# One four-chunk stage from the tree attention to the last experts, graph scores on TensorE, and scattered rows stored by partition

## The chip, the cores and the metric

The kernel runs on one core of a Trainium2 chip. The metric is the device time of one execution in microseconds (us); smaller is better. The engines of the core are TensorE (PE; PEld is its weight load), VectorE (DVE), ScalarE (ACT), GpSimd (POOL) and SyncE (SP, which only issues transfers). Each engine runs its own instruction list in order, and lists are tied together by semaphores.

## The reference

The input is 2 x 1024 tokens of 128 features, fp32. Four layers follow one another, each an attention and a feed-forward part; after each part stands `x = layernorm(x + part(x))`. The parts are: rotary causal attention; 8 experts that each pick their best tokens; attention with sinks and a window; a quantised linear layer; tree attention; a sign linear layer; graph attention with a norm of its own; 16 experts of which each token picks two. The change lies mainly from the end of the tree attention to the last experts:

```python
# sign linear layer (L2_ffn)
w = (weights >= 0.0) * 2.0 - 1.0
y = clip(einsum('bsi,oi->bso', x, w) * scale + bias, -100, 100)
x = layernorm(x + y)
# graph attention (L3_attn), H = 8 heads of 16
fl, fr = h @ Wl.T, h @ Wr.T                     # by heads
sl = einsum('bhnd,d->bhn', leaky(fl), att_l)    # leaky(v) = v if v > 0 else 0.01 v
sr = einsum('bhnd,d->bhn', leaky(fr), att_r)
p = softmax(sl[:, :, :, None] + sr[:, :, None, :], axis=-1)
y = h + (einsum('bhnm,bhmd->bhnd', p, fr) @ Wf.T)
part = (y - mean(y)) * rsqrt(var(y) + 1e-5) * ln_gamma + ln_beta
x = layernorm(x + part)
# experts (L3_ffn), E = 16, hidden 256
probs = softmax(x @ Wr + br); w, idx = top_k(probs, 2); w = w / sum(w)
y = x + sum over the two experts of w * (gelu(x @ W1[e] + b1[e]) @ W2[e] + b2[e])
x = layernorm(x + y)
```

## The kernel before, in words

The 2048 tokens are 16 tiles of 128 tokens (token on the partition); four tiles make a chunk. `x` holds the tokens, `xT` the same with features on partitions, `acc` the sum that the next norm reads. The program is a list of stages; each stage has a part for each engine, and an engine's list is these parts in the order of the stages. So the order of work on an engine is: all chunks of one stage, then all chunks of the next.

From the end of the tree attention the stages are: norm ln4, `sign_linear`, norm ln5, `graph_attention`, `inner_norm` (n3), norm ln6, `split_tokens`, `softmax_routing` (r3), `top_two` (g3), `experts` (m3), norm ln7.

A **norm** of a chunk has five steps: `stat` on DVE (L186 to L191), `root` on POOL (L196 to L200), `apply` on ACT (L205, four tiles), `turn` on PE (L213, four transposes), `copy_turned` on ACT (L220). On PE a norm that is turned also has `before_turn`, which calls `keep_awake` for 10, 2, 3 and 3 products of 128 x 512 whose result nobody reads (L133); `graph_attention` calls it for 12 and 3. These are called filling products below.

**sign_linear**: PE multiplies (L2487), DVE adds the bias (L2501) and clamps (L2504), POOL adds `x` (L2474). **graph_attention**: PE makes both sides' features of two tiles at a time (L2574, tokens on partitions), ACT copies them out of PSUM (L2609), DVE takes max(0.01 v, v) (L2625), then DVE multiplies one tile of the pair by the head weights and POOL the other (L2553 for both). When all eight pairs are done, one DVE reduction sums all scores (L2629). Two reductions give the maxima (L2632); PE turns them (L2578) and spreads them (L2581); DVE subtracts (L2643 to L2646), ACT takes the exponential (L2612), DVE weighs the values (L2653), PE sums them (L2586), DVE forms the contexts tile by tile (L2666), PE turns and multiplies them (L2594, L2600), DVE adds `x` (L2672). **inner_norm** adds beta to `x` on POOL (L2699), normalises, and on DVE multiplies by gamma and adds (L2710, L2712).

**experts** (m3): POOL splits each expert's weights into two fp16 parts (L1470 to L1476, twice for an expert) and once makes `acc = 2 x` (L1479, between the splits of the first and the second expert). For each expert and chunk PE runs an `up_step` (L1502, 6 products), ACT the gelu (L1563) and the upper half (L1569), DVE the lower half (L1598), PE a `down_step` (L1514, 24 products), DVE the weighted sum (L1612). The first two experts stand before a loop of seven turns of two experts, with the gates' transposes (L1527) and bias products (L1533) among their steps; the first transpose waits for the top-two choice.

**chosen_experts** (m0), far ahead of these stages, writes the tokens to DRAM as rows, gathers and scatters rows by index with POOL, and SP reads the scattered sums of each expert back (L955 for all but the last, L959 in four chunks for the last). Token 128 t + p is row 128 t + p there, so a partition's piece in a transfer is one row of 0.5 KB.

Of the kernel before, what the change touches and what calls it, by code (L numbers as in the profile page):

```python
# [13 lines left out]
B = 2  # L14
# [126 lines left out]
def layer_norm(nc, sb, sem, k, name, src, src_ready, x, xT, psum, groups=None):  # L141
# [8 lines left out]
    n = k.norms  # L150
    nt = k.norms_tr
    k.norms += NG
    vard, pool_chain, rstdd, normd, trd, xTd = k.ln_sems
    if xT is not None:
        k.norms_tr += NG
        xTt = xT[:, :].rearrange("p (t q) -> p t q", q=128)

    def groups_of(c):

        return max(i for i in range(NG) if any(4 * c <= t < 4 * c + 4 for t in tiles[i])) + 1  # L160

    def x_ready(eng, c):
        eng.wait_ge(normd, n + groups_of(c))

    def xT_ready(eng, c):
        eng.wait_ge(xTd, nt + groups_of(c))

    def group_ready(eng, i):
        eng.wait_ge(normd, n + i + 1)
# [5 lines left out]
    def before_turn(pe, i):  # L175

        if s.idle_bank is not None:
            if i == 0:
                pe.wait_ge(vard, n + 1)
            k.keep_awake([10, 2, 3, 3][i], s.idle_bank)  # L180
# [12 lines left out]
    def root(pool, i):  # L193
        pool.wait_ge(vard, n + i + 1)
        g = groups[i]
        nc.gpsimd.tensor_tensor(rstd[:, g], vareps[:, g], k.half[:, 0:len(tiles[i])], ALU.pow).then_inc(pool_chain, 1)  # L196
        pool.wait_ge(pool_chain, 2 * (n + i) + 1)
        nc.gpsimd.tensor_tensor(shift[:, g], mv[:, g, 0], rstd[:, g], ALU.mult).then_inc(pool_chain, 1)
        pool.wait_ge(pool_chain, 2 * (n + i) + 2)
        nc.gpsimd.tensor_scalar(shift[:, g], shift[:, g], -1.0, None, ALU.mult).then_inc(rstdd, 1)  # L200

    def apply(act, i):
        act.wait_ge(rstdd, n + i + 1)
# [3 lines left out]

    def turn(pe, i):
        group_ready(pe, i)
        if i >= 2:  # L210
            pe.wait_ge(xTd, nt + i - 1)
        for j, t in enumerate(tiles[i]):
            last = nc.tensor.transpose(psum[i % 2][:, 128 * j:128 * j + 128], x[:, t, :], k.ident[:, :])  # L213
        last.then_inc(trd, 1)

    def copy_turned(act, i):
        if xT is not None:
            act.wait_ge(trd, nt + i + 1)
            m = len(tiles[i])
            nc.scalar.activation(xTt[:, groups[i], :], psum[i % 2][:, 0:128 * m].rearrange("p (t q) -> p t q", t=m),  # L220
                                 ACT.Copy).then_inc(xTd, 1)

    s.stat, s.root, s.apply, s.turn, s.copy_turned = stat, root, apply, turn, copy_turned
# [601 lines left out]
def chosen_experts(nc, sb, sem, k, name, E, F, capacity, x, xT, x_ready, acc, G, G_ready, x16, x16_ready, x16_lower, early, w1_d, b1_d, w2_d, b2_d, index_d, bits_d,  # L825
# [100 lines left out]
    rows = rows_d.rearrange("(t p) w -> p t w", p=128)  # L926
    sums = [d.rearrange("(t p) d -> p t d", p=128) for d in sums_d]
# [440 lines left out]
def split_tokens(nc, sb, k, name, xT, xT_ready, at_once):  # L1368

    s = Stage()  # L1370
    sb.new_stage()
# [4 lines left out]

    def scalar(act):
        for c in range(NCH):
            xT_ready(act, c)
            nc.scalar.activation(x16[:, 0, 512 * c:512 * c + 512], xT[:, 512 * c:512 * c + 512], ACT.Copy).then_inc(up, 1)  # L1380
# [5 lines left out]
    s.lower = lower  # L1386

    def vector(dve):
        for c in range(NCH if at_once else 1):
            lower(dve, c)  # L1390
# [5 lines left out]
def experts(nc, sb, sem, k, name, E, F, x, x_ready, x16, x16_ready, acc, gate, gate_ready, w1_d, b1_d, w2_d, b2_d, banks, times_x):  # L1396
# [27 lines left out]
    GATES = {0: ("T", 0), 1: ("T", 1), 2: ("M", 0), 3: ("M", 1), 4: ("T", 2), 5: ("T", 3), 6: ("M", 2), 7: ("M", 3)}  # L1424
# [37 lines left out]
    def gpsimd(pool):  # L1462
        def split(turn, slot):

            done = SPLITS * (2 * turn + slot)
            pool.wait_ge(w_loaded[slot], 32 * (turn + 1))
            after(pool, down, 8 * turn + 4 * slot - 4, down0)
            pool.nop(nofuse=True)
            for n, (w, wh) in enumerate(((w1, w1h), (w2, w2h))):
                nc.gpsimd.tensor_scalar(w[:, slot, :], w[:, slot, :], WS, None, ALU.mult).then_inc(w_split, 1)  # L1470
                pool.wait_ge(w_split, w_split0 + done + 3 * n + 1)
                pool.nop(nofuse=True)
                nc.gpsimd.tensor_copy(wh[:, slot, 0, :], w[:, slot, :]).then_inc(w_split, 1)
                pool.wait_ge(w_split, w_split0 + done + 3 * n + 2)
                pool.nop(nofuse=True)
                nc.gpsimd.tensor_tensor(wh[:, slot, 1, :], w[:, slot, :], wh[:, slot, 0, :], ALU.subtract).then_inc(w_split, 1)  # L1476
        split(0, 0)
# [3 lines left out]
        split(0, 1)  # L1481
        with pool.Fori(1, E // 2) as turn:
            split(turn, 0)
            split(turn, 1)
# [7 lines left out]

    def tensor(pe):
        def up_step(turn, l):
            slot, c = l // 4, l % 4
            if c == 0:
                pe.wait_ge(w_split, w_split0 + SPLITS * (2 * turn + slot + 1))
            for f in range(FB):
                n = FB * l + f
                after(pe, gelu_done, 8 * FB * turn + n - 3, gelu0)  # L1500
                for wp, xp in PARTS:
                    last = nc.tensor.matmul(U[n % 4], w1h[:, slot, wp, 128 * f:128 * f + 128],  # L1502
                                            x16[:, xp, 512 * c:512 * c + 512], start=(wp + xp == 0), stop=(wp == 1))
                last.then_inc(up, 1)

        def down_step(turn, l):
            slot = l // 4
            q = 8 * turn + l
            pe.wait_ge(low_done, low0 + FB * q + FB)
            after(pe, s.acc_done, q - 1)  # L1510
            for j in range(4):
                for f in range(FB):
                    for hp, wp in PARTS:
# [1414 lines left out]
```

## Time and profile before

| what | before |
|---|---|
| runs | 1056.99, 1056.94, 1054.57 us; median 1056.94 us |
| the profiled execution | 1052.79 us, its span on the core 1051.0 us |
| mean granted TensorE clock | 0.921 of 2.4 GHz |
| busy over the span | PE 83%, DVE 71%, ACT 59%, POOL 40% |
| instructions | 22788 |

The span runs from the first to the last instruction; 1.79 us of the profiled execution lie outside it. The shares are means over all stages; the rows below look at the stages that change one by one.

### The profile page before, as it was taken

How to read it: one execution, taken by the hardware profiler on the slowest of the kernel's cores; microseconds unless marked ns; L12 is line 12 of the kernel's file. 1: busy time of each engine (PE TensorE's matmuls, PEld its weight loads, DVE VectorE, ACT ScalarE, POOL GpSimd, SP SyncE). 2: the span in 40 equal slices, each digit the busy share in tenths (PEclk: the TensorE clock that was granted, in tenths of full speed). 3: DMA queues.
4: the chain of work that ended last, by engine and by line, in shares of the span. 5: the costliest groups of instructions: out<-in, count | busy, mean ns of one | idle time of the engine just before them, and what ended most of it. 6: DMA issues, size and time to landing. Idle time of an engine off the chain costs nothing.

```text
span 1051.0 us, 22788 instructions
## 1 busy us (share of the span) xinstructions
PE 873.7 (83%) x7780; PEld 620.1 (59%) x7780; DVE 745.2 (71%) x1814; ACT 616.1 (59%) x1145; POOL 422.3 (40%) x497
## 2 busy tenths in 40 slices
PE   4899999999999997796946877997736469999994
PEld 3587878788877786463632653333424247767663
DVE  5677777777777754766778866344667668888886
ACT  3565666656556655224725347885531557888885
POOL 3554454555554533137756030000622713443442
PEclk9899999999999997898977886999878679999998
DMA  6720000100000001301461000000000000001001
GB/s 200 273 68 22 1 20 0 35 0 0 0 0 0 1 2 41 68 22 46 122 198 40 2 1 1 2 2 1 1 0 2 11 11 22 21 20 30 20 10 40
DMA packets 37820, 35.57 MB, mean 34 GB/s; under 512 B 6568, under 2 KB 28544, under 8 KB 37760
## 3 DMA queue, kind: packets, MB, share of 16 engines
q1 hardware_dynamic: 35968, 31.00, 9.7%
q0 software_dynamic: 1792, 3.79, 1.3%
q8 instruction: 36, 0.59, 0.2%
q14 instruction: 24, 0.20, 0.1%
HBM read 23.43 MB, written 11.34 MB: 33 GB/s over the span
## 4 chain that ended last, share of the span: by engine, by line
PE 48%; DVE 20%; POOL 12%; ACT 8%; issue 8%; DMA 2%; POOLq 0%; SPq 0%; DVEq 0%; ACTq 0%
PE psum L511 10%; PE psum L483 5%; PE psum L1502 5%; PE psum L497 4%; PE psum L1514 4%; POOL m_w L1470 3%; PE psum L2237 3%; ACT x L205 3%; POOL m_sums L978 2%; PE psum L463 2%; ACT area L2352 2%; POOL area L711 2%; DVE a_nmax L666 2%; PE psum L458 2%; DVE area L658 2%
## 5 line engine op out<-in xcount | busy, mean ns | idle before, releaser
L595 ACT ACTIVATE area<-psum,a_nmax 128x128 f32<-128x128 f32 (+2 forms) x192 | 105.0, 582 | 110.3 <-DVE a_nmax L666 96.5
L511 PE MATMUL psum<-area 128*128 128x129 f32 x1152 | 157.4, 282 | 3.2 <-DVE acc L677 1.8
L711 POOL TENSOR_TENSOR area<-area 128x512 f32<-128x512 f32 x64 | 81.2, 1269 | 179.7 <-DVE area L659 179.6
L666 DVE TENSOR_REDUCE a_nmax<-psum 128x1 f32<-128x128 f32 (+7 forms) x128 | 97.0, 758 | 70.6 <-PE psum L486 68.6
L511 PEld LDWEIGHTS psum<-area 128*128 128x128 f32 x1152 | 138.6, 192 | 13.3 <-issue 3.9
L196 POOL TENSOR_TENSOR ln_rstd<-ln_var_eps,half_exponent 128x4 f32<-128x4 f32 (+2 forms) x38 | 41.3, 1086 | 209.7 <-DVE ln_var_eps L191 209.1
L483 PE MATMUL psum<-area 128*128 128x512 f16 (+3 forms) x576 | 115.9, 329 | 4.7 <-ACT area L567 3.6
L1598 DVE TENSOR_TENSOR area<-area 128x512 f16<-128x512 f32 x128 | 88.4, 732 | 27.5 <-ACT area L1569 24.3
L1502 PE MATMUL psum<-area 128*128 128x512 f16 x384 | 96.9, 390 | 9.6 <-DVE area L1385 5.2
L605 ACT ACTIVATE area<-psum 128x128 f32<-128x128 f32 (+2 forms) x192 | 87.1, 489 | 25.9 <-PE psum L497 25.9
L1563 ACT ACTIVATE area<-psum,m_b1T 128x512 f32<-128x512 f32 x128 | 85.3, 688 | 28.8 <-DVE area L1598 18.4
L1514 PEld LDWEIGHTS psum<-area 128*128 128x128 f16 x1536 | 91.0, 98 | 16.0 <-issue 1.3
L1514 PE MATMUL psum<-area 128*128 128x128 f16 x1536 | 96.1, 219 | 1.1 <-DVE acc L1612 1.1
L205 ACT ACTIVATE x<-acc,ln_shift,ln_rstd 128x128 f32<-128x128 f32 x112 | 45.7, 482 | 78.7 <-POOL ln_shift L200 78.7
L497 PE MATMUL psum<-ident,area 128*128 128x128 f32 x576 | 85.0, 274 | 3.3 <-ACT area L595 1.3
L1470 POOL TENSOR_SCALAR m_w<-m_w 128x256 f32<-128x256 f32 x32 | 39.9, 1245 | 102.3 <-PE psum L1514 102.3
L133 PE MATMUL psum<-identh 128*128 128x512 f16 x140 | 46.7, 481 | 41.0 <-DVE ln_var_eps L191 41.0
L2352 ACT ACTIVATE area<-psum 128x1024 f32<-128x1024 f32 x72 | 69.8, 1021 | 14.3 <-PE psum L2237 13.1
L483 PEld LDWEIGHTS psum<-area 128*128 128x128 f16 x576 | 55.1, 98 | 37.8 <-DVE area L659 3.7
L497 PEld LDWEIGHTS psum<-ident,area 128*128 128x128 f32 x576 | 65.6, 141 | 18.5 <-ACT area L605 7.9
L718 POOL TENSOR_TENSOR area<-area 128x512 f16<-128x512 f32 x64 | 74.0, 1158 | 0.0
L1569 ACT ACTIVATE area<-area 128x512 f16<-128x512 f32 x128 | 72.8, 619 | 0.0
(324 smaller groups left out, 1679.4 us busy)
## 6 DMA issues: line engine op xcount, KB each, us to landing
m_sums<-area SPq DMA_DIRECT2D x28, 256.0 KB, 3.7
m_w<-L_ffn_W_in SPq DMA_DIRECT2D x32, 128.0 KB, 2.2
area<-L_ffn_W_in SPq DMA_DIRECT2D x15, 256.0 KB, 3.3
x<-L_attn_x_in SPq DMA_DIRECT2D x4, 256.0 KB, 4.2
m_rows<-x SPq DMA_DIRECT2D x4, 256.0 KB, 2.4
area<-m_sums SPq DMA_DIRECT2D x4, 256.0 KB, 3.4
out<-x SPq DMA_DIRECT2D x4, 256.0 KB, 2.3
area<-L_attn_w_aq_in SPq DMA_DIRECT2D x1, 512.0 KB, 6.0
```

The source lines that it names most:

```text
L483: last = nc.tensor.matmul(S[slot + half][:, 0:hi - lo], qT[:, qp, b, 128 * i:128 * i + 128], kT[:, kp, b, lo:hi], start=(qp + kp == 0), st ...
L497: last = nc.tensor.transpose(TR[no % 2][:, 128 * j:128 * j + 128], P[:, p % 2, 512 * g + 128 * j:512 * g + 128 * j + 128], k.ident[:, :])
L511: last = nc.tensor.matmul(o, PT[:, no % RING, j, :], vo[:, b, 4 * g + j, 0:129], start=(g == 0 and j == 0), stop=(4 * g + j == ORDER[p]))
L595: last = nc.scalar.activation(P[:, p % 2, 512 * hf:512 * hf + m], S[sl + hf][:, 0:m], ACT.Exp, bias=nmax[:, p % 2:p % 2 + 1])
L605: nc.scalar.activation(PT[:, no % RING, 0:m, :], TR[no % 2][:, 0:128 * m].rearrange("p (j q) -> p j q", j=m), ACT.Copy).then_inc(ptd, 1)
L666: nc.vector.reduce_max(nmax[:, p % 2:p % 2 + 1], pairs[p % 2][:, 0:128 * (ORDER[p] + 1)], AX.X, negate=True).then_inc(maxd, 1)
L711: nc.gpsimd.tensor_tensor(qk32[:, r % 2, :], t1[:, (r + 1) % 2, :], t2[:, (r + 1) % 2, :], ALU.add).then_inc(qk_sum, 1)
L1502: last = nc.tensor.matmul(U[n % 4], w1h[:, slot, wp, 128 * f:128 * f + 128], x16[:, xp, 512 * c:512 * c + 512], start=(wp + xp == 0), stop ...
L1514: last = nc.tensor.matmul(Y[l % 2][:, 128 * j:128 * j + 128], hT[:, l % 4, hp, f, 128 * j:128 * j + 128], w2h[:, slot, wp, 128 * f:128 * f ...
L1563: nc.scalar.activation(h32[:, n % 4, :], U[n % 4], ACT.Gelu, scale=1.0 / WS, bias=b1T[:, bass.ds(2 * FB * turn + FB * (l // 4) + f, 1)]).t ...
L1598: nc.vector.tensor_tensor(hT[:, l % 4, 1, f, :], h32[:, n % 4, :], hT[:, l % 4, 0, f, :], ALU.subtract).then_inc(low_done, 1)
L2352: nc.scalar.activation(P[:, i % RING, 2 * p:2 * p + 2, :].rearrange("p c n -> p (c n)"), triples[m % 3], ACT.Exp).then_inc(ed, 1)
```

## The change

A new stage, `from_tree_to_experts`, replaces ln4, `sign_linear`, ln5, `graph_attention`, `inner_norm`, ln6, `split_tokens`, the routing and the choice as stages of their own, and also takes over the first steps of m3. It writes out each engine's order by hand, chunk by chunk, so that a chunk goes on to the next step while the others are still in an earlier one. The SP part loads in the same order as before. Besides the order:

- The filling products of this stretch are gone. Those of ln1, far ahead, stay.
- `ln4.stat` of the first two chunks stands inside the tree attention's DVE list.
- sign_linear: PE adds the bias by a bf16 product per tile ahead of the main one (split on POOL into three bf16 parts), DVE clamps out of PSUM and DVE, not POOL, adds `x`.
- Graph attention: features of a chunk and side are one 512-column product with features on partitions; ACT writes 0.01 v, DVE the maximum with PSUM; PE sums the scores (each 128 x 128 block of the result times an 8-column matrix of head weights); PE makes the values by token in a product of their own; maxima are taken by batch half; the tile-wise multiplications of values and contexts are one instruction for four tiles; ACT copies the sums.
- `add_beta` waits for ln5's chunk only. In m3 the `up_step` of the first expert's chunks 0 and 1, their gelu and lower half, both first weight splits and `acc = 2 x` are issued in the new stage, and the gates' steps come two steps later.
- m0's rows and sums are stored by partition: token 128 t + p is row 16 p + t, and c_index follows. The gathers and scatters keep their form; a partition's piece in a read-back is 8 KB, and 2 KB for the last expert's chunks.

The diff, cut to what is spoken of:

```diff
-    rows = rows_d.rearrange("(t p) w -> p t w", p=128)
-    sums = [d.rearrange("(t p) d -> p t d", p=128) for d in sums_d]
+    rows = rows_d.rearrange("(p t) w -> p t w", p=128)
+    sums = [d.rearrange("(p t) d -> p t d", p=128) for d in sums_d]
...
-    GATES = {0: ("T", 0), 1: ("T", 1), 2: ("M", 0), 3: ("M", 1), 4: ("T", 2), 5: ("T", 3), 6: ("M", 2), 7: ("M", 3)}
+    GATES = {2: ("T", 0), 3: ("T", 1), 4: ("M", 0), 5: ("M", 1), 6: ("T", 2), 7: ("T", 3), 8: ("M", 2), 9: ("M", 3)}
...
-        for l in range(8):
-            up_step(0, l)
-            lagging(down_step, 0, l, LAG)
-            gates(*GATES[l])
+        for l in range(2, 8):
+            up_step(pe, 0, l)
+            down_step(pe, 0, l - LAG)
+            gates(pe, *GATES[l])
...
+    def beside_tree(dve):
+        ln4.stat(dve, 0)
+        ln4.stat(dve, 1)
...
+    def hundredth(act, c, side):
+        act.wait_ge(ft, place[c, side])
...
+        nc.scalar.activation(A[:, c % 2, side, :], banks[3 + side], ACT.Copy, scale=0.01).then_inc(hd, 1)
...
+    def leaky(dve, c, side):
+        dve.wait_ge(hd, place[c, side])
+        nc.vector.tensor_tensor(A[:, c % 2, side, :], A[:, c % 2, side, :], banks[3 + side], ALU.max).then_inc(lk, 1)
...
+    def scores(pe, c, side):
...
+        for j in range(4):
+            last = nc.tensor.matmul(score_bank(b)[:, side, 4 * (c % 2) + j, :], A[:, c % 2, side, 128 * j:128 * j + 128],
+                                    att_by_head[:, side, :], start=True, stop=True)
...
+    def tensor(pe):
...
+        ln5.turn(pe, 3)
+        graph.turn_max(pe, 0)
+        graph.scores(pe, 0, 0)
+        graph.features(pe, 3, 1)
+        graph.scores(pe, 1, 0)
+        graph.features(pe, 2, 0)
+        graph.scores(pe, 2, 1)
+        graph.spread_max(pe, 0)
+        graph.by_token(pe, 1)
+        graph.scores(pe, 3, 1)
+        graph.turn_max(pe, 1)
+        graph.features(pe, 3, 0)
+        graph.scores(pe, 2, 0)
+        graph.spread_max(pe, 1)
+        graph.scores(pe, 3, 0)
+        graph.by_token(pe, 2)
+        graph.by_token(pe, 3)
+        graph.sums(pe, 0)
+        graph.sums(pe, 1)
...
+        ln6.turn(pe, 0)
+        r3.chunk_logits(pe, 0)
+        m3.up_step(pe, 0, 0)
+        ln6.turn(pe, 1)
+        r3.chunk_logits(pe, 1)
+        ln6.turn(pe, 2)
+        ln6.turn(pe, 3)
+        m3.up_step(pe, 0, 1)
+        r3.chunk_logits(pe, 2)
+        r3.chunk_logits(pe, 3)
```

How the lists move is seen best on the engines themselves. On PE, before, the end of ln5 and the graph attention read (L2565 and up are `graph_attention`; "area" are its tiles):

```order
L213 MATMUL psum<-ident,x 128x128 x4
L2565 MATMUL psum<-ident,g_w 128x128 x3
L2574 MATMUL psum<-area,xT 128x256 x16
L2578 MATMUL psum<-ident,area 16x128
L2581 MATMUL psum<-area 128x16
L133 MATMUL psum<-identh 128x512 x12
L2586 MATMUL psum<-area 128x136 x16
L133 MATMUL psum<-identh 128x512 x3
L2594 MATMUL psum<-ident,area 128x128 x4
```

Of the change, the same place on PE from the last turn of ln5 (L219) on; L2631 are features, L2651 scores, L2640 values by token, L2657 and L2661 the maxima, L2666 the sums:

```order
L219 MATMUL psum<-ident,x 128x128 x4
L2657 MATMUL psum<-ident,area 8x128
L2651 MATMUL psum<-g_att_by_head,area 128x8 x4
L2631 MATMUL psum<-xT,area 128x512
...
L2661 MATMUL psum<-area,g_ones 128x8
L2640 MATMUL psum<-area,xT 128x128 x4
...
L2640 MATMUL psum<-area,xT 128x128 x8
L2666 MATMUL psum<-area,g_ones 128x136 x16
L2672 MATMUL psum<-ident,area 128x128 x8
```

The features of all chunks no longer stand behind the last turn; most scores stand on PE between them, and no filling products are left.

On DVE, before, the inner norm follows the last of four additions (L2672) as a block of its own, and ln6's block follows it:

```order
L2672 TENSOR_TENSOR acc<-psum,x 128x512 x4
L186 BN_STATS ln_stats<-acc 128x6 x4
L189 BN_AGGR ln_mean_var<-ln_stats 128x2 x4
L191 TENSOR_SCALAR ln_var_eps<-ln_mean_var 128x4
...
L2710 TENSOR_TENSOR area<-area,n_gamma 128x512
L2712 TENSOR_TENSOR acc<-area 128x512
...
L186 BN_STATS ln_stats<-acc 128x6 x4
```

Of the change, the same place on DVE (L2777 is the addition, L2815 and L2817 the inner norm's end, L188 to L193 `stat`):

```order
L2777 TENSOR_TENSOR acc<-psum,x 128x512
L188 BN_STATS ln_stats<-acc 128x6 x4
L191 BN_AGGR ln_mean_var<-ln_stats 128x2 x4
L193 TENSOR_SCALAR ln_var_eps<-ln_mean_var 128x4
L2815 TENSOR_TENSOR area<-area,n_gamma 128x512
L2817 TENSOR_TENSOR acc<-area 128x512
L188 BN_STATS ln_stats<-acc 128x6 x4
L191 BN_AGGR ln_mean_var<-ln_stats 128x2 x4
L193 TENSOR_SCALAR ln_var_eps<-ln_mean_var 128x4
L2777 TENSOR_TENSOR acc<-psum,x 128x512
```

Chunk 0 is through the inner norm and in ln6 (the second `stat`) before chunk 3 has left the graph attention (the last row).

On ACT the end of the stretch reads, of the change (L207 `apply`, L226 `copy_turned`, L1385 the upper half of the tokens, L1581 gelu, L1587 upper half of the hidden layer, L826 the routing's exponential):

```order
L207 ACTIVATE x<-acc,ln_shift,ln_rstd 128x128 x4
L1581 ACT_TABLE_LOAD
L1581 ACTIVATE area<-psum,m_b1T 128x512 x2
L1587 ACTIVATE area<-area 128x512 x2
L207 ACTIVATE x<-acc,ln_shift,ln_rstd 128x128 x4
L226 ACTIVATE xT<-psum 128x512
L1385 ACTIVATE area<-xT 128x512
...
L826 ACT_TABLE_LOAD
L826 ACTIVATE area<-area 128x256
L1581 ACT_TABLE_LOAD
L1581 ACTIVATE area<-psum,m_b1T 128x512 x2
```

Before, this place holds one table load, behind the routing's exponential; now a first gelu stands ahead of ln6's last chunk, and two more table loads with it.

## Rows read from the trace of the kernel before

**Rows 1.** Windows: length, busy PE, PEld, DVE, ACT, POOL (instructions), clock, DMA share, GB/s.

```profile
734.70:764.50 29.80, 20.61 (x97) 11.55 (x97) 16.84 (x82) 15.73 (x39) 17.94 (x31) 0.83 0.00 1
764.50:802.90 38.40, 20.27 (x105) 14.61 (x105) 30.35 (x73) 7.29 (x14) 6.03 (x8) 0.78 0.00 1
802.90:840.80 37.90, 15.55 (x99) 11.06 (x99) 24.53 (x89) 18.78 (x43) 27.86 (x36) 0.77 0.03 8
840.80:851.60 10.80, 2.74 (x6) 0.72 (x6) 9.56 (x25) 4.09 (x7) 4.00 (x6) 0.66 0.08 24
851.60:878.60 27.00, 26.69 (x235) 18.31 (x236) 17.41 (x40) 18.74 (x32) 4.74 (x6) 0.89 0.04 11
784.00:794.00 10.00, 5.20 (x15) 2.06 (x15) 7.82 (x21) 0.42 (x1) 0.00 (x0) 0.56 0.00 0
878.60:1030.00 151.40, 147.00 (x1649) 105.87 (x1649) 133.51 (x331) 129.56 (x219) 61.59 (x78) 1.00 0.07 19
```

**Rows 2.** Timeline of ln4: start, us, engine, line, operation, [idle before, releaser].

```profile
734.63 0.86 DVE L186 BATCH_NORM_STATS2 ln_stats<-acc 128x6 f32<-128x128 f32 x4
736.01 0.86 DVE L186 BATCH_NORM_STATS2 ln_stats<-acc 128x6 f32<-128x128 f32 x4
736.16 4.45 PE L133 MATMUL psum<-identh 128*128 128x512 f16 x10 [2.18 <-DVE ln_var_eps L191]
736.19 1.03 POOL L196 TENSOR_TENSOR ln_rstd<-ln_var_eps,half_exponent 128x4 f32<-128x4 f32 x1 [111.92 <-DVE ln_var_eps L191]
742.00 1.63 ACT L205 ACTIVATE x<-acc,ln_shift,ln_rstd 128x128 f32<-128x128 f32 x4
743.53 0.57 ACT L220 ACTIVATE xT<-psum 128x512 f32<-128x512 f32 x1
743.68 0.66 PE L213 MATMUL psum<-ident,x 128*128 128x128 f32 x4 [0.59 <-ACT x L205]
```

**Rows 3.** Timeline of the graph attention, with ln5's last apply.

```profile
762.90 1.64 ACT L205 ACTIVATE x<-acc,ln_shift,ln_rstd 128x128 f32<-128x128 f32 x4
...
766.31 7.17 PE L2574 MATMUL psum<-area,xT 128*128 128x256 f32 x32 [0.74 <-ACT area L2606]
...
768.19 0.69 DVE L2625 SCALAR_TENSOR_TENSOR area<-area 128x512 f32<-128x512 f32 x1 [8.50 <-ACT area L2609]
...
782.97 4.42 DVE L2629 TENSOR_REDUCE area<-area 128x256 f32<-128x4096 f32 x1
...
794.54 4.01 PE L2586 MATMUL psum<-area 128*128 128x136 f32 x32 [0.62 <-DVE area L2653]
...
801.23 1.71 DVE L2666 TENSOR_TENSOR area<-area 128x128 f32<-128x128 f32 x8
801.27 1.16 PE L2600 MATMUL psum<-area 128*128 128x128 f32 x8 [0.69 <-ACT area L2617]
```

**Rows 4.** Timeline: the same routing product at m0 (clock 0.50) and in ln6.

```profile
413.04 1.72 PE L793 MATMUL psum<-m_r_wr,xT 128*128 128x8 f32 x8
...
829.69 1.03 PE L793 MATMUL psum<-m_r_wr,xT 128*128 128x16 f32 x8
```

**Rows 5.** Timeline: from the routing to the first turn of m3's loop.

```profile
840.94 2.74 PE L1502 MATMUL psum<-area 128*128 128x512 f16 x6 [5.17 <-DVE area L1385]
...
842.76 1.28 ACT L1563 ACT_TABLE_LOAD   x1
...
861.87 1.50 PE L1514 MATMUL psum<-area 128*128 128x128 f16 x24
...
878.58 1.47 PE L1502 MATMUL psum<-area 128*128 128x512 f16 x6
```

**Rows 6.** Chain that ended last, at the end of m0: start, us, what.

```profile
543.87 6.66 DMA area<-m_sums
...
550.62 2.50 DVE acc L1272 x4
...
555.81 0.69 DVE acc L915
```

More of the change, by code:

```diff
@@ new lines, in down_step @@
+    def down_step(pe, turn, l):
+        slot = l // 4
+        q = 8 * turn + l
+        pe.wait_ge(low_done, low0 + FB * q + FB)
+        after(pe, s.acc_done, q - 1)
+        for j in range(4):
+            for f in range(FB):
+                for hp, wp in PARTS:
+                    last = nc.tensor.matmul(Y[l % 2][:, 128 * j:128 * j + 128], hT[:, l % 4, hp, f, 128 * j:128 * j + 128],
+                                            w2h[:, slot, wp, 128 * f:128 * f + 128],
+                                            start=(f == 0 and hp + wp == 0),
+                                            stop=(f == FB - 1 and hp == 1))
+        last.then_inc(down, 1)
@@ new lines, in scalar, with scale_gates, lower @@
+                step(act, turn, l)
+    def scale_gates(dve):
+        dve.wait_ge(gate_ready, 1)
+        k.links(dve, nc.vector.tensor_scalar(gs[:, :, :], gate[:, :, :], 1.0 / WS, None, ALU.mult))
+    def lower(dve, turn, l):
+        for f in range(FB):
+            n = FB * l + f
+            dve.wait_ge(upper_done, upper0 + 8 * FB * turn + n + 1)
+            nc.vector.tensor_tensor(hT[:, l % 4, 1, f, :], h32[:, n % 4, :], hT[:, l % 4, 0, f, :],
+                                    ALU.subtract).then_inc(low_done, 1)
@@ new lines, in add @@
+    def add(dve, turn, l):
+        slot, c = l // 4, l % 4
+        dve.wait_ge(down, down0 + 8 * turn + l + 1)
+        src = Y[l % 2]
+        if l >= 4 or not isinstance(turn, int) or turn > 0:
+            dve.wait_ge(s.acc_done, 8 * turn + l - 3)
+        else:
+            dve.wait_ge(prepared, qb + 1)
+        for j in range(4):
+            t = 4 * c + j
+            last = nc.vector.scalar_tensor_tensor(acc[:, t, :], src[:, 128 * j:128 * j + 128],
+                                                  gs[:, t, bass.ds(2 * turn + slot, 1)], acc[:, t, :],
+                                                  ALU.mult, ALU.add)
+        last.then_inc(s.acc_done, 1)
@@ new lines, in product @@
+    def product(pe, c):
+        pe.wait_ge(cts, cts0 + c + 1)
+        for j in range(4):
+            last = nc.tensor.matmul(banks[CTX_BANK[c]][:, 128 * j:128 * j + 128], ctxT[:, c % 2, 128 * j:128 * j + 128], wT[:, 2, :],
+                                    start=True, stop=True)
+        last.then_inc(mm2, 1)
+    s.turn_weights, s.features, s.by_token, s.scores, s.turn_max, s.spread_max, s.sums, s.turn, s.product = (
+        turn_weights, features, by_token, scores, turn_max, spread_max, sums, turn, product)
```

942 lines of the change are left out of this document (570 added, 372 removed).

## The prediction

> **What bounds the kernel now.** I read the windows first, cut where the stages hand over: 734.7 is where the tree attention's last addition ends, 764.5 the end of ln5's last apply, 802.9 the last context of the graph attention, 840.8 the routing's first DVE instruction, 851.6 the gates, 878.6 the first up step of m3's loop. In the loop PE is busy 147.0 of 151.4 us at clock 1.00 [rows 1]: PE bounds it, and the change alters nothing inside. In the 143.9 us ahead of it no engine is full: PE is busy 85.9 us (fillers with it), DVE 98.7, ACT 64.6 [rows 1]. The time goes where one engine works and the others wait for all four chunks. The timelines show where. In the graph attention PE has made all features in 7.17 us, but DVE and POOL weigh eight pairs from 768.19 to 782.97, and then one reduction takes 4.42 [rows 3]: 30.35 of the segment's 38.4 us are DVE's, 7.29 ACT's [rows 1]. In ln4 a chunk costs 1.4 in stat (734.63 to 736.01), some 1.6 in root (1.03 and two small ones), 1.63 in apply, 0.66 in turn, 0.57 in the copy [rows 2].
>
> **The change, segment by segment.** Times are on the profiled execution (1052.79 us; the median of the runs, 1056.94, lies 4.15 above).
>
> First segment, 29.8 us now. Two stats, of chunks that the tree attention finishes early, are done within it: 2.8 us of DVE work there, nothing if DVE waits at that place and 2.8 if its work sets the tree's end; I take 0.2, nearer to nothing, since the tree's list on DVE is short (masks and the heads' ends). ACT then has the longest list up to ln5's last apply: eight applies of 1.63 (13.0), seven copies of 0.57 (4.0), four of the new 0.01 v copies, of the same 512 columns out of PSUM, hence 0.57 too (2.3), two small copies (0.7): 20.0. It begins about 736.0, since its first copy waits for PE's weight transposes behind the tree's last product. Some eight hand-overs of the 0.59 that PE waits for an apply [rows 2] add 5. That ends at 761.0 to 762; I take 761.5, a gain of 3.0 on 764.54 [rows 3]. DVE's new clamp and addition replace a bias addition, a clamp and POOL's addition and stay below ACT's pace. The bias products are four bf16 ones of 128 columns a chunk; 24 fp16 ones take 1.50 [rows 5], so four take 0.25, a microsecond in all, beside ACT.
>
> Second segment, 38.4 now. Gone are the eight pairs and the reduction: 14.8 + 4.4 = 19.2 [rows 3]. In their place PE has the longest list after ln5's last apply: a turn 0.66 [rows 2]; six score steps; three features; three value steps; four small products for the maxima. 16 feature products of 256 columns took 7.17, 0.45 each, so one of 512 columns costs 0.9 [rows 3]. A value step is four products like L2600's, 1.16 [rows 3]. A score step, four products with few columns, is nearest to the routing's four, 1.03 with the clock up, 1.72 at clock 0.50 [rows 4]; not below the 0.66 of four transposes. So 0.7 + 6.2 + 2.7 + 3.5 + 1.2 (four small ones with their waits, an estimate) = 14.3, and 2 of waits: 777.8. A copy and the weighing, now two instructions of 0.69 [L2625, rows 3] and a small one, take it to 780.2; the second half's sums 2.0, half of 4.01 [rows 3], a copy 0.4, three small ones 1.1, two contexts of 0.69 in place of eight tiles in 1.71 [rows 3]: 785.2. That is 17.7 ahead of 802.94 [rows 3], 14.7 of it here.
>
> Third, 37.9 now. DVE's list up to the first lower half is four additions (2.8), seven stats (9.8), three inner-norm ends of two 0.69 (4.2), a lower half (0.6): 17.4, to 802.7. Behind it stand a chain over PE and ACT: up step 2.7 (low clock, 840.94 [rows 5]), turn 1.1, copy and upper half 1.3, an apply 1.7, table load and gelu step 3.8 (1.28 [rows 5] and four ACT instructions), an apply 1.7, a turn 1.1, the second up step 2.7, two logit steps at 1.72 [rows 4], 0.5 of hand-overs: 20. The routing begins about 822.5, 18.3 ahead: 0.6 gained here, since the first expert's steps now stand in it. POOL's splits, in this segment now, lie ahead of their use; its 27.86 busy us [rows 1] leave room.
>
> A rule speaks against this place. The row shows a table load of 1.28, and nothing of a further price. The Trainium skill, ScalarE: Activation LUTs, What ACT_TABLE_LOAD costs, adds a drain of about 1.38 us to each switch of set; by it the sum would be 1.4 less for the load ahead of the first gelu, and no run here shows that as yet. The loads at the routing's exponential and behind it wait for nothing that is on the path; uncovered they would cost 1.28 each.
>
> Fourth, 10.8 now: the same routing and choice. No gain.
>
> Fifth, 27.0 now, PE busy 26.69 [rows 1]. Two up steps (1.47 each) and a down step (1.50) [rows 5] are already done: 4.4 less at most. The gates' chain comes two steps later in the list and PE starts from a low clock, so 2.2 to 4.4; I take 3.3.
>
> The sum is 3.0 + 14.7 + 0.6 + 3.3 = 21.6, less 0.2 for the stats in the tree.
>
> The clock: it is 0.56 in 784 to 794 although PE is busy for 5.20 us, mostly fillers [rows 1]; the products with few columns ran at 0.50 in m0 [rows 4]. The new list is full of these. If the clock is up for the features and down for the scores, six steps cost 0.69 more: 4.1 off.
>
> The read-back of m0: a read of 1 MB in 0.5 KB pieces takes 6.66 us on the chain, then DVE adds for 2.50 and works 2.7 on quantised weights until 555.81 [rows 6]. With 8 KB pieces the read is shorter, but the scatters and the last chunks set the end as well: between 0 and 2.7, the work that covers the last chunks; I take 1.0.
>
> So 21.4 − 4.1 + 1.0 = 18.3: 1034.5 on the profiled execution, 1038.6 for the median.
>
> **The rivals.**
>
> *The clock stays low through the graph attention.* Without fillers nothing fills PE's pauses. For it: 0.56 in the window above, and 736.16, where ten fillers run for 4.45 us in the wait for the first norm [rows 2]; this is gone. Against: PE's list has few gaps there. The PE list at 1.67 times its time (1.72 to 1.03 [rows 4]) adds 9.6, the sums and the last products some 4, the first segment's products 5.5: 19 in place of 4.1, a gain of 3.4 and 1053.5; half of it 1046. The Trainium skill, TensorE: Matmul & The Clock Gate, Part 1, says the same as a rule: the throttled state is the default, and activity releases it. The trace agrees at 784 to 794 (0.56).
>
> *The clock stays up, the chunks interlock as written.* Then the 4.1 stay, and the waits may be 2 shorter, the read-back 2 better: 22.4 to 26.4 gained, 1030.5 to 1034.5. For it: the dense PE list; against: ln6 and the routing stay light for PE, as the 0.77 of the third segment shows [rows 1].
>
> *Slower: the written orders lock each other.* Every engine's list is in order, and a chunk that waits holds back those behind it. A turned norm's chunk in the flow costs ACT's 2.2 us (1.63 and 0.57); by itself it costs 1.4 + 1.6 + 1.63 + 0.66 + 0.57 and some 0.4 of hand-overs [rows 2], 6.2: 4.0 more. With five of the sixteen chunks by themselves the 18.3 are gone, with six the time is 5.7 above before, 1062.6. Against: neighbours in each list belong to different chunks, so a wait is mostly covered.
>
> *The change does little.* The graph attention's chain of maxima, exponential, weighing and sums is still a chain over all tiles of a half; if the third segment grows by what the second saves (PE's first expert steps in the norms' way), 14 us go back: about 1053 to 1057.
>
> **How the numbers follow.** Likeliest 0.44, the time 1038.6, its own range 1035 to 1043; clock up 0.27, 1030.5 to 1034.5; clock low 0.20, 1046 to 1053.5; little change 0.04; slower 0.05. This measurement can tell about 0.3%, 3.2 us, from no change. Below 1053.8 lie the first three but for a little: faster 0.90; same 0.05; slower 0.05. The range 1030 to 1050 leaves out the last two cases and the outer part of the clock's two, 0.2 in all.
>
> **What would show it.** Right: ln5's last apply near 761.5 against the tree's end; no pair loop and no 4.42 reduction; contexts done some 50 us after the tree's end (68.2 now); routing some 88 after it (106.1 now); the first loop turn about 122 after it (143.9 now); score steps near 1.0 to 1.7. Wrong: granted clock under 0.7 in the features and scores; ACT or DVE idle over 2 us at a time in the norms; m0's scatters slower than now; the tree attention longer; a table load with a pause behind it that holds up ln6's last chunk.

## The result, and the profile after

| | before | after |
|---|---|---|
| runs taken together | 1056.97 us (4 runs) | 1029.82 us (1032.00, 1031.24, 1027.41, 1028.40) |
| the profiled execution | 1052.79, span 1051.0 | 1032.00, span 1030.2 |
| mean granted clock | 0.921 | 0.919 |

The ratio is 0.973 [0.9673, 0.9787]: 2.7% faster. The time lies 0.18 us below the range and 8.8 below the forecast. The median of before is above its profiled execution by 4.2, that of after below its own by 2.2, so profile against profile shows 20.8 us, the medians 27.1. The same kernel, run again beside before on three other occasions (an occasion: kernels timed side by side), gave 0.978, 0.9765 and 0.9773, 23 to 24 us; all its 22 executions lie between 1024.7 and 1036.6 with a median of 1031.1. Those three medians, 1030.57 to 1032.85, lie inside the range, so the 0.18 by which the first falls out of it is chance; the distance of 7.5 to 8.8 from the forecast is not. The gain is read below as 23 to 27.

The windows of after, cut at the landmarks of [rows 1] (tree's last addition, ln5's last apply, last context, the routing's first DVE instruction, first gate transpose, first loop turn, its last up step); the columns are those of [rows 1]:

```profile
736.87:761.87 25.00, 19.79 (x111) 14.88 (x110) 17.18 (x71) 19.05 (x46) 12.67 (x21) 0.86 0.00 1
761.87:784.90 23.03, 20.98 (x141) 18.38 (x142) 13.32 (x36) 7.20 (x15) 9.01 (x14) 0.93 0.01 1
784.90:821.03 36.13, 18.89 (x91) 14.08 (x90) 26.49 (x93) 25.88 (x52) 18.78 (x25) 0.65 0.05 16
821.03:831.43 10.40, 5.08 (x30) 3.25 (x28) 9.12 (x25) 4.00 (x6) 0.00 (x0) 0.66 0.00 0
831.43:854.90 23.47, 22.64 (x199) 16.62 (x199) 17.13 (x40) 14.11 (x24) 4.42 (x6) 0.86 0.05 13
854.90:1010.80 155.90, 151.74 (x1661) 108.39 (x1661) 133.12 (x328) 131.18 (x221) 61.59 (x78) 0.98 0.07 19
```

The reader is to see three things. The first five stretches together have shrunk from 143.9 to 118.0 us: 4.8, 15.4, 1.7, 0.5 and 3.4. In the second, PE is busy 91% of the time at a clock of 0.93 (0.86 in the three other traces of this kernel), without one filling product; before it was busy 53% at 0.78 [rows 1]. And the clock is now low where it was not expected to matter: 0.65 in the third stretch, and 0.98 in the loop, which in before ran at 1.00 and took 153.0 where this takes 155.9.

The timeline of after around ln5's last apply, with the score steps (L2651), features (L2631) and the sums (L2666), shows how the list on PE is filled:

```profile
757.31 0.95 PE L2651 MATMUL psum<-g_att_by_head,area 128*128 128x8 f32 x8
760.23 1.64 ACT L207 ACTIVATE x<-acc,ln_shift,ln_rstd 128x128 f32<-128x128 f32 x4
760.40 1.13 PE L2631 MATMUL psum<-xT,area 128*128 128x512 f32 x2
...
764.64 0.95 PE L2651 MATMUL psum<-g_att_by_head,area 128*128 128x8 f32 x8
765.45 1.10 PE L2631 MATMUL psum<-xT,area 128*128 128x512 f32 x2
766.39 0.95 PE L2651 MATMUL psum<-g_att_by_head,area 128*128 128x8 f32 x8
767.27 0.38 PE L2661 MATMUL psum<-area,g_ones 8*128 8x8 f32 x2
767.59 1.16 PE L2640 MATMUL psum<-area,xT 128*128 128x128 f32 x8
...
775.36 2.04 PE L2640 MATMUL psum<-area,xT 128*128 128x128 f32 x8 [0.78 <-ACT area L2698]
777.19 4.66 PE L2666 MATMUL psum<-area,g_ones 128*128 128x136 f32 x32
```

The score steps between the features take 0.95, not 1.72; the last values by token (775.36) and the sums run at a lower clock, 2.04 and 4.66 where the same step took 1.16 at 767.59 and the sums of before 4.01 [rows 3]; scores and features of the earlier chunks are done while ACT still applies ln5 to the last one. The pair loop of [rows 3] and its 4.42 us reduction are gone.

### The profile page after: what moved, and what is told of

It reads as the page before. It is cut to its first block, busy times and chain, and to the rows that moved or that the text cites. A ratio compares the mean times of both kernels' runs of the same rounds, so it can differ in the third digit from the quotient of the medians.

```text
span 1030.2 us, 22828 instructions
## 1 busy us (share of the span) xinstructions
PE 882.6 (86%) x7812; PEld 634.8 (62%) x7812; DVE 730.9 (71%) x1784; ACT 622.1 (60%) x1154; POOL 414.9 (40%) x494
## 4 chain that ended last, share of the span: by engine, by line
PE 50%; DVE 20%; POOL 12%; ACT 8%; issue 8%; DMA 2%; POOLq 0%; SPq 0%; DVEq 0%; ACTq 0%
PE psum L518 10%; PE psum L490 5%; PE psum L1516 5%; PE psum L504 4%; PE psum L1528 4%; POOL m_w L1477 3%; PE psum L2251 3%; POOL m_sums L985 3%; ACT x L207 3%; PE psum L470 2%; ACT area L2366 2%; DVE a_nmax L673 2%; POOL area L718 2%; PE psum L465 2%; DVE area L665 2%
## 5 line engine op out<-in xcount | busy, mean ns | idle before, releaser
L1616 DVE TENSOR_TENSOR area<-area 128x512 f16<-128x512 f32 x128 | 88.9, 736 | 33.2 <-ACT area L1587 31.6
L1528 PEld LDWEIGHTS psum<-area 128*128 128x128 f16 x1536 | 94.7, 99 | 17.1 <-issue 2.9
L1581 ACT ACTIVATE area<-psum,m_b1T 128x512 f32<-128x512 f32 x128 | 85.6, 688 | 32.0 <-PE psum L1516 16.8
L1516 PE MATMUL psum<-area 128*128 128x512 f16 x384 | 100.0, 399 | 5.5 <-POOL area L1483 4.2
L1528 PE MATMUL psum<-area 128*128 128x128 f16 x1536 | 99.9, 222 | 1.1 <-DVE acc L1630 1.1
L490 PEld LDWEIGHTS psum<-area 128*128 128x128 f16 x576 | 55.2, 99 | 38.4 <-DVE area L666 3.7
L2366 ACT ACTIVATE area<-psum 128x1024 f32<-128x1024 f32 x72 | 69.8, 1021 | 14.1 <-PE psum L2251 13.0
L207 ACT ACTIVATE x<-acc,ln_shift,ln_rstd 128x128 f32<-128x128 f32 x112 | 45.7, 482 | 51.9 <-POOL ln_shift L202 51.9
L1587 ACT ACTIVATE area<-area 128x512 f16<-128x512 f32 x128 | 72.8, 619 | 0.0
L1630 DVE SCALAR_TENSOR_TENSOR acc<-psum,area,acc 128x128 f32<-128x128 f32 x256 | 71.4, 340 | 1.0 <-PE psum L1528 0.7
```

The costliest lines, as they stand in the source:

```text
L490: last = nc.tensor.matmul(S[slot + half][:, 0:hi - lo], qT[:, qp, b, 128 * i:128 * i + 128], kT[:, kp, b, lo:hi], start=(qp + kp == 0), st ...
L1528: last = nc.tensor.matmul(Y[l % 2][:, 128 * j:128 * j + 128], hT[:, l % 4, hp, f, 128 * j:128 * j + 128], w2h[:, slot, wp, 128 * f:128 * f ...
L1581: nc.scalar.activation(h32[:, n % 4, :], U[n % 4], ACT.Gelu, scale=1.0 / WS, bias=b1T[:, bass.ds(2 * FB * turn + FB * (l // 4) + f, 1)]).t ...
L1616: nc.vector.tensor_tensor(hT[:, l % 4, 1, f, :], h32[:, n % 4, :], hT[:, l % 4, 0, f, :], ALU.subtract).then_inc(low_done, 1)
L2366: nc.scalar.activation(P[:, i % RING, 2 * p:2 * p + 2, :].rearrange("p c n -> p (c n)"), triples[m % 3], ACT.Exp).then_inc(ed, 1)
```

## The experiments

My theory at first was that the new operations (scores on PE, no reduction, values of four tiles at once) bring most of the gain and would keep 14 to 18 us of it in the old order. The rival was that the interlocked chunks bring it. The kernel after was run again three times with the experiments, on three other occasions:

> The changed kernel once more, beside the others of this call and with more rounds. If the 27 us between the medians is the change itself, the ratio comes out at 0.973 to 0.976 again. If part of it is the draw of the executions (the two profiled ones differ by 20.8 us only), it comes out at 0.977 to 0.981, a gain of 20 to 24 us.

> The changed kernel again, as the measure for the others of this call: a ratio of 0.973 to 0.978 as in the two measurements so far.

> The changed kernel, as the measure for this call: 0.975 to 0.978.

Measured: 1032.85, 1030.60 and 1030.57 us; 0.978 [0.9752, 0.9809], 0.9765 [0.9726, 0.9804], 0.9773 [0.9746, 0.98]. The five stretches took 117.9, 116.9 and 116.9 in these traces, 118.0 in the one above: they are steady, and the rest of the spread lies outside them. Of the four traces of this kernel, the loop's first up step is slow in the one above alone:

```profile
854.90 2.74 PE L1516 MATMUL psum<-area 128*128 128x512 f16 x6
857.43 2.77 PE L1528 MATMUL psum<-area 128*128 128x128 f16 x24
```

The 155.9 of the loop follow; in the next trace the first up step took 1.47 and the loop 153.4, nearly as before. So 2.5 to 2.9 us of the profile's loss are a draw of the clock at the loop's entry (chance that differs from one execution to the next).

**Operations or order.** The new stage with all its operations, but each step for four chunks before the next step:

```diff
-        graph.add(dve, 0)
-        n3.ln.stat(dve, 0)
-        graph.add(dve, 1)
...
+        for c in range(4):
+            graph.add(dve, c)
+        for c in range(4):
+            n3.ln.stat(dve, c)
+        for c in range(4):
+            n3.finish(dve, c)
```

> The change's operations in the old order of stages: ln4 of all chunks, sign linear of all, ln5 of all, graph attention in its own order, inner norm, ln6, tokens' halves, routing's products, and the first two expert steps last. Theory one (the operations): scores on TensorE and merged instructions bring most, so 14 to 18 us of the gain stay, 1039 to 1043. Theory two (the chunks): the interlocking brings most, so under 8 us stay, 1049 or more.

Measured: 1054.35 us, 0.9985 [0.996, 1.0009]. My theory fell: in the old order the operations, with the other parts of the change, bring nothing that can be measured. Its windows, cut at the first four landmarks:

```profile
739.72:768.28 28.56, 15.13 (x77) 12.01 (x76) 13.82 (x65) 16.04 (x41) 11.18 (x21) 0.68 0.00 1
768.28:802.61 34.33, 31.99 (x175) 25.86 (x176) 16.03 (x41) 10.31 (x21) 9.94 (x14) 0.82 0.00 1
802.61:846.33 43.72, 22.00 (x119) 16.36 (x118) 24.88 (x92) 24.67 (x52) 18.50 (x25) 0.61 0.05 13
```

In the graph attention they save 4.1 us (34.3 for 38.4): DVE's work has gone to PE, and PE is now full there, 32.0 of 34.3, because nothing of it can start before ln5 has ended, and because its first products run at the low clock (0.50 from 768 to 772, where two feature products take 3.62; one takes 1.10 at the high clock). In after only 20.98 of PE's work lie in this stretch. The third stretch is 5.9 longer than before, with the first expert's steps in it and the clock at 0.61.

**Filling products, in three places.** Before without those of ln4, ln5, ln6 and the graph attention; the old order of the new operations with fillers in the norms as before; and the change with 16 and 12 in ln6:

```diff
-        k.keep_awake(12, banks[7])
...
-        k.keep_awake(3, banks[7])
...
-        ln4.idle_bank = banks[0]
...
-        ln5.idle_bank = banks[4]
...
-        ln6.idle_bank = banks[4]
```

> The kernel before, without the filling products of ln4, ln5, ln6 and the graph attention, nothing else. Theory one (the fillers carry the clock there): the granted clock falls under 0.6 from 736 to 830 and the time grows by 5 us or more. Theory two (the clock is held by real work or not at all; fillers do little): within 3 us of before, since each filler also stands in PE's list ahead of a turn.

> The stage-by-stage version with the filling products of the kernel before put back ahead of the turns of ln4, ln5 and ln6 (10, 2, 3 and 3). Theory one (the order's worth is covered waits): the three segments stay long with the clock up, 136 to 140 us from the tree's end to the loop in place of 140.5, and the time is at most 5 us under the stage-by-stage version. Theory two (its worth is mostly the clock): under 130 us there, ratio 0.990 or less.

> The change with 16 filling products ahead of ln6's first turn and 12 ahead of its last, where PE idles for 5.5 and 4.2 us and the granted clock is 0.65. Theory one (in the third segment the low clock costs, since turns, up steps and logits stand on the path there): the routing begins 2 to 3.5 us earlier. Theory two (DVE and ACT set the pace there): within 1 us of the change, or later by what the fillers overrun.

Measured: 1060.52 us, 1.0039 [1.0019, 1.006]; 1048.61, 0.9935 [0.9909, 0.996]; 1025.07, 0.9688 [0.9659, 0.9717]. The first says that before's fillers were worth 4 us, between the two theories (5 or more, under 3); the windows of that kernel show the clock that they held up (0.83, 0.78 and 0.77 in [rows 1]):

```profile
740.62:771.49 30.87, 14.19 (x61) 11.04 (x61) 16.24 (x81) 15.65 (x39) 17.92 (x31) 0.66 0.00 0
771.49:813.32 41.83, 20.65 (x90) 17.48 (x90) 29.99 (x73) 7.40 (x14) 6.02 (x8) 0.68 0.00 1
813.32:851.18 37.86, 14.96 (x81) 13.72 (x81) 23.16 (x89) 18.74 (x43) 27.86 (x36) 0.62 0.03 8
```

The second: the old order with fillers gains 5 us on the one without. Its windows, cut at the first four landmarks:

```profile
737.27:763.02 25.75, 19.27 (x113) 11.98 (x112) 13.74 (x66) 16.03 (x41) 11.16 (x21) 0.93 0.00 1
763.02:797.54 34.52, 32.37 (x175) 26.72 (x176) 16.27 (x41) 10.30 (x21) 9.93 (x14) 0.80 0.00 1
797.54:838.01 40.47, 22.04 (x138) 13.81 (x136) 25.35 (x92) 24.66 (x52) 18.48 (x25) 0.79 0.05 14
```

With the clock held up at 0.93, the first stretch is 25.75 in stage order too, near the 24.0 to 25.1 of after; what the order still gives lies in the second stretch (34.5 against 23.0 to 24.2) and the third (40.5 against 36.1). So the gain divides into some 0.65% for the operations and the storage with fillers, and 1.6% (0.9935 to 0.9773 on the same occasion) for the order, which in the first stretch also does what the fillers do. Not run were the old operations in the new order, and the new operations one by one; so whether the order would pay without them is not shown. The third kernel, the change with fillers in ln6, took 2.0 from the stretch before the routing in its trace (34.1 for 36.1). Its ratio is lower than any of after's and equal to that of routing first (below) on the same occasion; but after was not run there, so what fillers in ln6 bring to the whole time is not shown.

**The last norms.** The change up to the contexts; from there to the routing by stages:

```diff
-        n3.finish(dve, 0)
-        ln6.stat(dve, 0)
-        graph.add(dve, 3)
...
+        for c in range(4):
+            n3.finish(dve, c)
+        for c in range(4):
+            ln6.stat(dve, c)
```

> The change's chunk order up to the contexts, then the old order of stages (additions, inner norm, ln6, halves, logits, and the two expert steps last). With all in stage order the segment from the contexts to the routing took 43.7 us in place of 36.1, and the two segments ahead of it 14.9 us more. Theory one (the halves add up): this gives back 7 to 8 us of the change's gain, a ratio about 0.007 above the change's. Theory two (the chunks pay only in the graph attention, and the tail's 7.6 us were the low clock of that one execution): under 3 us given back.

Measured: 1033.30 us, 0.9805 [0.9763, 0.9848], beside after's 0.9765 [0.9726, 0.9804]. In the trace its third stretch takes 43.7 against 36.2: 7.5 us in the segment. In the medians 2.7 are seen, and the intervals overlap. So what the interlocking there is worth in the whole time is not settled; in the traces the larger part of the order's gain lies ahead of the contexts (28.6 and 34.3 in stage order, 24.0 and 24.2 in after's third trace: 14.7, against 7.5).

**The storage of m0's rows.** Undone in after, and done alone in before:

```diff
-    rows = rows_d.rearrange("(p t) w -> p t w", p=128)
...
+    rows = rows_d.rearrange("(t p) w -> p t w", p=128)
...
```

> The change with m0's rows stored as before (row 128 t + p), all else kept. If the read-back pays, this is slower than the change by 1 to 2.7 us. If the scatters take back what the read gains, as the changed kernel's trace reads (scatters 3 us later, read-back 3 us shorter), it is within 0.7 us of the change.

> The kernel before with rows by partition alone. If the read-back pays as taken (1.0, at most 2.7), the ratio is 0.997 to 0.9995 and the first read of 1 MB takes near 5.3 us in place of 6.7. If the scatters give it back, it is 1.000 within 0.001.

Measured: 1035.04 us, 0.9796 [0.977, 0.9822], where after has 1032.85; and 1051.10, 0.9961 [0.9935, 0.9986]. The end of m0 on the chain of waits (start, us, what), of before with the rows by partition, then of the change:

```profile
539.11 2.87 DMA m_sums<-area,m_slots
542.00 4.98 DMA area<-m_sums
547.07 2.50 DVE acc L1272 x4
```

```profile
543.30 3.41 DMA m_sums<-area,m_slots
546.73 5.31 DMA area<-m_sums
552.13 2.50 DVE acc L1279 x4
```

and of the change with the rows by token:

```profile
541.94 5.27 DMA m_sums<-area,m_slots
547.28 6.12 DMA area<-m_sums
553.49 2.50 DVE acc L1279 x4
```

The read-back of 6.66 [rows 6] falls to about 5, and the landing of the last scatters in front of it, whose form has not changed, falls too (5.27 and 6.12 together against 3.41 and 5.31: 2.7 less). By the ratios the storage is worth 4.1 us in before and 1.7 in after, where the two intervals overlap.

**The first expert's steps ahead of the routing.** They were moved behind it on ACT, DVE and PE (its edit is shown, without DVE's part); in another kernel the last two gate transposes stand ahead of the down steps of their place; both, with `acc = 2 x` on ACT instead of POOL, are in a third; 16 fillers in ln6 are added to the third and to the first in two more:

```diff
-        m3.step(act, 0, 0)
         ln6.apply(act, 3)
...
+        r3.scalar(act)
+        m3.step(act, 0, 0)
         m3.step(act, 0, 1)
-        r3.scalar(act)
...
-        m3.up_step(pe, 0, 1)
         r3.chunk_logits(pe, 2)
         r3.chunk_logits(pe, 3)
+        m3.up_step(pe, 0, 1)
```

> The change, but with the routing ahead of the first expert's two gelu steps: the second up step behind the last logits on PE, both gelu steps behind the routing's exponential on ACT, both lower halves behind the choice on DVE. In the changed kernel's trace 1.28 of table load, 2.4 of gelu and 2.8 of an up step stand on the path from ln6's third apply to the routing, and the last segment is 3.4 us shorter than before. Theory one (these steps delay the gates by more than they give): the routing begins 5 to 6.5 us earlier, the loop 2 to 4 us earlier, ratio 0.974 to 0.976. Theory two (the early steps pay, as the prediction's 3.3): 2 to 3 us slower than the change, 0.980 to 0.981.

> The version with the routing ahead of the first gelu steps once more. By the traces (114 us from the tree's end to the loop in place of 117 to 118) it is 3 us faster than the change, a ratio 0.003 lower. If the early steps pay as the prediction had it, it is not.

> The change, with the last two gates' transposes ahead of the down steps of their place, so that the last two bias products don't wait in a bunch ahead of the loop. Theory one (PE's light stretch at the loop's entry lets the clock fall there, 2.74 for an up step in place of 1.47): the first loop turn runs at the high clock, the time from gates to the loop's end is 2 to 3 us shorter than the change's 179.4. Theory two (the clock falls there by the draw of the execution): no change beyond 1 us.

> The change with the routing ahead of the first gelu steps, the last gates' transposes early, and acc = 2 x made by ACT behind those gelu steps in place of POOL's instruction. With the routing first the stretch from routing to gates grew from 10.4 to 14.1. Theory one (POOL's 5.4 us instruction ran beside DVE's choice and slowed it): with ACT doing it the stretch is 10.4 again, and the loop begins 3 to 4 us earlier than with the routing first alone, ratio 0.965 to 0.970. Theory two (the lower halves behind the choice, or ACT's gelu steps, hold it up): the stretch stays near 14.

> The version before, with 16 filling products ahead of ln6's first turn. Theory one (clock): turns, logits and up steps behind it at the high clock, the routing 1 to 2 us earlier. Theory two (DVE and ACT set the pace): the same within 1 us.

> The same with 16 filling products ahead of ln6's first turn. By the traces of the pair with ACT's 2 x (30.1 and 29.0 us from the contexts to the routing), 1 us less than the version without. If the fillers only draw, no difference beyond 1 us.

| kernel | median us | ratio to before | after, same occasion |
|---|---|---|---|
| routing first | 1025.41 | 0.9689 [0.966, 0.9717] | not run |
| routing first, again | 1023.27 | 0.9716 [0.9684, 0.9748] | 0.9773 |
| gates early | 1027.01 | 0.9716 [0.9687, 0.9745] | not run |
| both, 2 x on ACT | 1026.83 | 0.9735 [0.9701, 0.977] | 0.9765 |
| both, with fillers | 1025.89 | 0.9705 [0.9673, 0.9738] | 0.9765 |
| routing first, fillers | 1023.56 | 0.9712 [0.968, 0.9744] | 0.9773 |

Routing first has the lowest median and beats both kernels on the same occasion: 1023.27 beside 1030.57 and 1054.05. Here the timeline of after shows what the early steps cost:

```profile
808.91 1.28 ACT L1581 ACT_TABLE_LOAD   x1
810.21 1.26 ACT L1581 ACTIVATE area<-psum,m_b1T 128x512 f32<-128x512 f32 x2
811.36 1.15 ACT L1587 ACTIVATE area<-area 128x512 f16<-128x512 f32 x2
812.40 1.64 ACT L207 ACTIVATE x<-acc,ln_shift,ln_rstd 128x128 f32<-128x128 f32 x4
814.09 1.12 PE L219 MATMUL psum<-ident,x 128*128 128x128 f32 x4 [4.18 <-ACT x L207]
815.00 2.77 PE L1516 MATMUL psum<-area 128*128 128x512 f16 x6
817.56 3.43 PE L800 MATMUL psum<-m_r_wr,xT 128*128 128x16 f32 x16
```

The last apply of ln6 (812.40) stands behind a table load and a gelu step, and the last routing products behind the second up step; PE idles 4.18 us for that apply, then does both at the low clock (0.50 from 813 to 821). With the routing first the stretch takes 30.5 and 30.3 instead of 36.1. Part of it is given back, as the timeline of that kernel (the second run) shows:

```profile
813.55 2.72 PE L1516 MATMUL psum<-area 128*128 128x512 f16 x6 [1.76 <-ACT area L1581]
821.21 2.74 PE L1528 MATMUL psum<-area 128*128 128x128 f16 x24 [4.94 <-DVE area L1616]
823.75 0.76 PE L1541 MATMUL psum<-ident,area 128*16 128x128 f32 x4
```

The down step waits for the lower half (L1616), which DVE now makes behind the choice, and the first gate transpose waits behind it: 14.1 from the routing to the gates instead of 10.4. I had put these 14.1 down to POOL's `acc = 2 x` beside the choice; in the third kernel, with that on ACT, it is 14.13 again, so that theory fell. Fillers on top took 1.2 and 1.0 us from the stretch before the routing in two pairs of traces, and nothing that can be told in the medians (1023.56 and 1023.27; 1025.89 and 1026.83). For the gates alone nothing can be said: after was not timed beside them, and in their trace the stretch behind the gates, 23.2, lies inside after's 22.0 to 23.5.

## Why the prediction missed

It foresaw the kernel faster, but its sum for the five stretches, 21.4, or 17.3 with the clock term, falls short of the 25.8 to 27.0 measured in after's four traces; the case that came is the rival "the clock stays up, the chunks interlock as written", which I had given 0.27 and 1030.5 to 1034.5. The marks came out at 48.0 us from the tree's end to the contexts (some 50 foretold), 84.2 to the routing (88) and 118.0 to the first loop turn (122, the clock term not counted). Step by step:

- **First stretch.** Forecast 3.0, measured 4.8 and, in two other traces, 4.7 and 5.8. ACT is the busiest beside PE, 19.05 of 25.0, where I had 20.0; ln5's last apply was to come 26.8 behind the tree's end and came 24.0 to 25.1 behind: the list a microsecond shorter, and the start and the hand-overs together 5 to 6 in place of 6.8.
- **Second stretch.** Forecast 14.7 ahead of the clock term and 10.6 with it; measured 15.4, and 14.2 in the three other traces. PE's list from ln5's last apply to the sums was to take 16.3 and took 15.3 (761.87 to 777.19).
- **The clock term, the step that failed.** I took 4.1 off because six score steps at 1.72 were to follow one another at a low clock. They do not: features and values by token stand between them, the granted clock is 1.00 from 759 to 775, and all eight score steps take 0.95 to 1.03 in each of the four traces of this kernel. For the scores the term is 0. The clock falls behind them, 0.57 from 775 to 779 after waits of PE of 0.40 and 0.78: the last values by token and the sums cost 1.5 us more there (2.04 and 4.66 for 1.16 and 4.01), and 2.8 to 2.9 in the three other traces (sums 5.91 to 5.99). That loss was not forecast and lies inside the 15.4 and 14.2. The row of [rows 4] that I sized it by comes out of a wait of PE, as the timeline of before shows ahead of it, where the turns are as slow (1.11, not 0.66); the scores come out of work:

```profile
410.54 1.11 PE L213 MATMUL psum<-ident,x 128*128 128x128 f32 x4 [5.44 <-ACT x L205]
```

  The Trainium skill, TensorE: Matmul & The Clock Gate, Part 1, has the throttled state as the default that activity releases. The trace agrees (1.00 from 759 to 775 with PE busy for 14.2 of the 16 us, 0.50 from 793 to 797 with PE idle), and the rule spoke for this change here and not against it.
- **The read-back.** Forecast 1.0, measured 4.1 alone in before and about 1.7 in after. I had bounded it by 2.7, the work that covers the last chunks, and left out that the scatters ahead of it land sooner.
- **Third, fourth and fifth.** Forecast 0.6, 0 and 3.3 (the terms of the third stretch lead to 822.7, not 822.5, so 0.4 and not 0.6); measured 1.7, 0.5 and 3.4 (4.8 to 4.9 for the last in the other traces). I had the first expert's chain standing in the way of the last chunk and took no gain for it; routing first shows what it cost, 5.6 us of the stretch and 0.6% of the time. The drain of about 1.38 us that the Trainium skill, ScalarE: Activation LUTs, What ACT_TABLE_LOAD costs, adds to a table load is not seen: the load of 1.28 at 808.91 ends at 810.19, and the gelu starts at 810.21; the trace of before had the same already (load at 842.76, gelu at 844.05).
- **Not in the sum.** The loop is not untouched: where the clock is low at its entry, its first turns pay up to 2.9 us. And the scatters of m0, far ahead, took 45.2 from the first issue to the end of the last where before's took 42.2; slower scatters were named as a sign of being wrong, and no price was set for them. A forecast made against one profiled execution carries that; I added the 4.15 that before's median lay above it as if it were part of the kernel.

With a clock term of 0 and 1.7 to 4.1 for the read-back the forecast would have read 1031.4 to 1033.8, beside 1029.8 to 1032.9 measured. That this comes so near is in part luck: the stretches gained 4.4 to 5.6 more than the 21.4 in that sum, and the draws named next took about as much away.

The stage's gain of 25.8 in the profile and 20.8 of span differ by what these draws took: 2.9 in the loop, 3.0 in the scatters, 1.5 ahead of ln0, less what the read-back and smaller segments gave. Both of the last lie ahead of every changed instruction, but for where the rows lie. The scatters took 44.3 to 46.5 in 14 of the 15 traces of kernels with the new stage, with the rows by token too, and 42.2 to 42.7 in one of them and in the three without it. The lines of PE in the stretch from 500 to 552, where m0's up products run (mean ns of one behind the comma), of after and of the one with fast scatters (both, with 2 x on ACT); the second line stands in after's second trace too, word for word:

```profile
L1110 PE MATMUL psum<-area 128*128 128x512 f16 x60 | 15.3, 410 | 2.1 <-issue 2.1
```

```profile
L1110 PE MATMUL psum<-area 128*128 128x512 f16 x60 | 13.8, 379 | 2.1 <-issue 2.1
```

In after's profiled execution the up products are slower, with a granted clock of 0.83 from 500 to 510 where the kernel with fast scatters has 1.00. But in after's second trace they are as fast as in the kernel with fast scatters, and its scatters still took 44.7. So the clock is not the cause in every trace, and why the new stage should have a part in it was not settled.

## What to carry to other kernels

When four independent chunks pass through a dozen short steps on four engines, look at the order before the operations: here the same instructions stage by stage gave 0.15%, with fillers 0.65%, interlocked 2.3%. Work moved to an idle engine brought little in the old order, where it could not start before its stage did. In the first two stretches real products of other chunks, put between the light ones, did what filling products did (clock 0.86 and 0.86 to 0.93, with the fillers of before 0.83 and 0.78); in the third they did not (0.62 to 0.65 against 0.77). Work of the next stage that fits "into a pause" should not stand on the in-order lists ahead of the last chunk of this one; here it cost 0.6%.

## What the runs showed of the hardware

- Products with few columns between others ran at a clock of 1.00 from 759 to 775 when PE came out of work, and the routing's ran at 0.50 when it came out of a wait of 4 to 5 us (817.56 in after, 413.04 in [rows 4]).
- Reading 1 MB back in pieces of 8 KB took 4.8 to 5.4 us against 6.1 to 6.7 in pieces of 0.5 KB, and the indirect scatters ahead of it landed in 2.6 to 3.7 instead of 4.0 to 6.3, though their own form was the same; the rows that they write lie elsewhere.
- POOL's one instruction over 2048 columns stretched a DVE instruction beside it from 0.69 to 3.09 us; with `acc = 2 x` on ACT the same instruction took 0.69. In after it was not on the path, since DVE then waited for ACT:

```profile
807.39 0.69 DVE L1394 TENSOR_TENSOR area<-xT,area 128x512 f16<-128x512 f32 x1 [2.01 <-ACT area L1385]
...
814.12 5.38 POOL L1491 TENSOR_SCALAR acc<-x 128x2048 f32<-128x2048 f32 x1 [7.03 <-ACT x L207]
815.21 3.09 DVE L1394 TENSOR_TENSOR area<-xT,area 128x512 f16<-128x512 f32 x1 [1.90 <-ACT area L1385]
```
